# Softmax sums of a 16-head attention: taken by the exponential instructions' accumulator on ScalarE instead of by VectorE

### Which function is being tuned?

```python
q = _rmsnorm(_rope(q), q_norm_w)          # [B, 16 heads, 64 tokens, 64]
k = _rmsnorm(_rope(k), k_norm_w)          # one key head for all
mask = (cols <= rows) & (rows - cols <= WINDOW)
scores = jnp.einsum('bqgtd,bqgsd->bqgts', q, k) * scale
scores = jnp.where(mask[None, None, None], scores, NEG)
attn = jax.nn.softmax(scores, axis=-1)
out = jnp.einsum('bqgts,bqgsd->bqgtd', attn, v)
return out.transpose(0, 3, 1, 2, 4).reshape(Bx, Tx, QPG * N_KV * D_HEAD) @ wo.T
```

### What was edited?

Each exponential also gives the sum of its 64 results (`accum_out`), written to that head's column of `p_sum`. VectorE's sum and the semaphore wait behind it are gone; the reciprocals stay on VectorE, and everything else stays in its place.

```diff
@@ softmax_exp(n, h), on ScalarE
                     ins = go(p_sc[:, n % 2, at * SEQ:(at + 1) * SEQ], score_ps[h][:, q * SEQ:(q + 1) * SEQ],
                              ACT.Exp, bias=p_neg[:, n % 2, at:at + 1],
-                             scale=q_rms[c][:, j * HEADS + at:j * HEADS + at + 1])
+                             scale=q_rms[c][:, j * HEADS + at:j * HEADS + at + 1],
+                             accum_out=p_sum[:, n % 2, at:at + 1])
                 ins.then_inc(e_ready, 1)
@@ softmax_sum(n), on VectorE
                 dve.wait_ge(e_ready, 2 * n + 2)
-                order(vec.tensor_reduce(p_sum[:, n % 2], p_sc[:, n % 2].rearrange("p (h s) -> p h s", s=SEQ), AX_X, ALU.add))
-                order.wait()
                 wait_if(dve, p_ready, n - 1)
                 vec.reciprocal(p_inv[:, n % 2], p_sum[:, n % 2]).then_inc(inv_ready, 1)
```

### What does the profiler show before the change?

How to read it: one execution, slowest core, us unless ns; L and a number is a source line. 1 busy time by engine, 2 the same in 40 slices (tenths; PEclk the granted TensorE clock), 3 DMA queues, 4 the chain that set the end, 5 groups by cost and what they waited for, 6 DMA issues and landing times.

```text
span 320.5 us, 6138 instructions; the slowest of 8 cores (311.0 to 320.5 us)
## 1 busy us (share of the span) xinstructions
PE 300.1 (94%) x2243; PEld 241.7 (75%) x2243; DVE 228.3 (71%) x550; ACT 178.9 (56%) x396; POOL 147.7 (46%) x215
## 2 busy tenths in 40 slices
PE   8599999999989999999999998999999999797893
PEld 6498989898979898889998885446457767565782
DVE  2637575878789787766576798268876697857685
ACT  1367676767666767685767762112133396295350
POOL 4006467868676666635565463011243247324321
PEclk9899999999999999999999998599999599989687
DMA  6981000000000000000000000000000000000000
GB/s 124 294 246 49 2 2 0 3 0 2 0 0 3 0 3 0 0 2 0 2 2 2 0 1 2 0 2 0 2 0 2 2 2 0 2 2 0 3 0 18
DMA packets 4139, 6.21 MB, mean 19 GB/s; under 512 B 1642, under 2 KB 2880, under 8 KB 3854
## 3 DMA queue, kind: packets, MB, share of 16 engines
q1 hardware_dynamic: 4110, 5.83, 6.7%
HBM read 5.69 MB, written 0.13 MB: 18 GB/s over the span
## 4 chain that ended last, share of the span: by engine, by line
PE 60%; DVE 18%; ACT 9%; issue 6%; POOL 3%; DMA 2%; SPq 1%; POOLq 0%; DVEq 0%; ACTq 0%
PE bank L738 10%; PE bank L740 10%; PE bank L920 6%; PE bank L754 5%; PE bank L725 4%; PE bank L752 3%; PE bank L751 3%; ACT ah_h L1275 3%; PE bank L912 3%; ACT h_sb L1268 2%; DMA pT<-in_w_blocks_dram 2%; DVE y_hl L1559 2%; PE bank L716 2%; DVE ah_l L1566 2%; DVE prod L1577 2%
## 5 line engine op out<-in xcount | busy, mean ns | idle before, releaser
L1566 DVE TENSOR_TENSOR ah_l<-bank,ah_h 128x450 fp32r<-128x450 f32 (+1 forms) x88 | 53.6, 609 | 45.2 <-ACT ah_h L1275 44.3
L522 POOL TENSOR_TENSOR prod<-prod,abar 128x450 f32<-128x450 f32 (+1 forms) x44 | 45.9, 1043 | 77.0 <-ACT prod L1283 77.0
L1275 ACT ACTIVATE ah_h<-bank 128x450 fp32r<-128x450 f32 (+1 forms) x88 | 47.1, 535 | 46.9 <-PE bank L740 46.4
L738 PE MATMUL bank<-mix,h_sb 128*128 128x150 f32 x336 | 72.6, 297 | 0.0
L740 PE MATMUL bank<-mix,h_sb 97*128 97x150 f32 x336 | 70.7, 291 | 0.0
L738 PEld LDWEIGHTS bank<-mix,h_sb 128*128 128x128 f32 x336 | 56.7, 191 | 5.9 <-ACT h_sb L1268 1.4
L740 PEld LDWEIGHTS bank<-mix,h_sb 97*128 97x128 f32 x336 | 53.8, 191 | 0.0
L1268 ACT ACTIVATE h_sb<-bank 128x512 f32<-128x512 f32 (+1 forms) x86 | 49.7, 595 | 3.8 <-PE bank L725 1.6
L530 POOL TENSOR_TENSOR prod<-prod 128x444 f32<-128x444 f32 x41 | 40.1, 979 | 6.2 <-POOL prod L522 0.5
L725 PE MATMUL bank<-w_hl,y_hl 128*128 128x512 f32 (+1 forms) x86 | 38.0, 446 | 3.6 <-DVE y_hl L1559 3.6
L751 PE MATMUL bank<-ah_h,w_h 128*128 128x450 f32 (+1 forms) x88 | 36.3, 412 | 0.1
(11 more groups left out here) (260 smaller groups left out, 523.8 us busy)
## 6 DMA issues: line engine op xcount, KB each, us to landing
lat_w<-in_lat_w_dram SPq DMA_DIRECT2D x1, 1024.0 KB, 7.3
vw<-in_q_w_dram SPq DMA_DIRECT2D x1, 1024.0 KB, 8.4
rows<-in_rows_dram SPq DMA_DIRECT2D x1, 516.0 KB, 6.5
pT<-in_w_blocks_dram SPq DMA_DIRECT2D x2, 256.0 KB, 6.0
vw<-in_e_w_dram SPq DMA_DIRECT2D x1, 512.0 KB, 8.7
x_t<-in_x_dram SPq DMA_DIRECT2D x1, 281.2 KB, 6.6
p_sc<-in_mask_dram SPq DMA_DIRECT2D x1, 256.0 KB, 8.5
e_w<-in_e_w_dram SPq DMA_DIRECT2D x1, 256.0 KB, 8.6
```

Of the source, the lines that this page charges most:

```text
L522: ins = tt(nodes, nodes, abar[:].unsqueeze(1).to_broadcast([CH, width // V, V]), ALU.mult)
L738: mm(ah_ps[pair][:, at:at + 2 * V], h0_sb[:, u % 2, 0, chans], mix[:, 0], start=(q == 0), stop=False, skip_group_check=True)
L1275: go(ah_h[:, pair, 0:width], ah_ps[pair][:, 0:width], ACT.Copy).then_inc(ah_high, 1)
L1566: tt(ah_l[:, pair, 0:width], ah_ps[pair][:, 0:width], ah_h[:, pair, 0:width].bitcast(F32), ALU.subtract).then_inc(ah_ready, 1)
```

### How fast was the old version?

| what | value |
|---|---|
| median time | 322.87 us |
| the profiled execution: its time, and the span of its slowest core | 322.31 us, 320.5 us |
| spans of the eight cores | 311.0 to 320.5 us |
| granted TensorE clock of the cores, share of full | 0.942 to 0.983 |
| busy: TensorE / VectorE / ScalarE / GpSimd | 300.1 / 228.3 / 178.9 / 147.7 us |
| the chain that ended last, share of the span | PE 60%, DVE 18%, ACT 9%, issue 6%, POOL 3% |
| 64 exponentials, busy | 19.7 us, 420 ns each |

### Did it help?

The kernel now needs 0.96% more time.

The changed kernel takes 324.55 us (median of 8 executions, 324.09 to 325.07) beside 321.06 us before (median of 8, 320.17 to 323.68). The ratio is 1.0096, 95% interval 1.0064 to 1.0129, so the change costs about 3.1 us, between 2.1 and 4.1; the two medians are 3.5 us apart.

What follows compares the result with a forecast made beforehand. No single engine was taken to fill the time; the attention's chain passes between engines. Middle stage +1.5 us and last stage +3.3 us made +4.8 us, predicting 327.6 us, 8 times in 10 between 323.5 and 332.5.

Steps and rivals of the forecast that it cites:

- A read of the accumulator is an instruction of its own: Rotary attention, ScalarE: each of 64 exponentials gains a separate instruction reading an accumulator into one column.
- It costs 0.14 us: ScalarE, each accumulator read: between 0.07 us (overlapped) and 0.18 us, taken as 0.14 us for waiting on its exponential.
- Three of the four sums are on the chain: VectorE's softmax sums: first, second and last lie on the chain, so at most 3.6 us of 4.9 comes back.
- About 2 us of ScalarE's idle time and 1.2 us of the sums take part of it, so the middle stage pays 1.5 us: Blocks 0 and 1: reads add 4.5 us ahead of the norms' squares, partly absorbed, leaving +1.5 us.
- The last stage pays 3.3 us: Blocks 2 and 3: 32 reads of 0.14 us make 4.5 us, less the last sum's 1.2 us: +3.3 us.
- Slower by over 1%: Whole kernel: the outcome of a time more than 1% longer after the change, given chance 0.63.
- almost free at 0.02 us: ScalarE reads inside the overlap: 64 cost 1.3 us against 3.6 us of sums, kernel about 320.6 us; no chance of its own.

### Why the forecast had the direction right and its terms wrong

**The main cause.** Each `accum_out` is a second instruction on ScalarE, a read of the accumulator. It moves the next exponential's start from 0.295 to 0.382 us after the last one's, 0.087 us for each of 64 heads, 5.6 us in all, while of the four sums of 1.2 us that VectorE lost only the last gave anything back, 0.9 to 1.3 us. I measured the stage of blocks 0 and 1 (between the two roots of the query norms) in all four combinations of accumulator and sums: a median of 24.3 us wherever the accumulator was in, of 22.2 us wherever it was out, with the sums or without. So the accumulator costs 2.1 us there and the sums are worth nothing there. The last stage, that of blocks 2 and 3 (from the second root to the last reciprocal), is 1.9 us longer after the change (20.05 for 18.19), the last sum's return already taken off.

**The step that failed** is the price of the read, taken as 0.14 us where it is 0.087. Two more terms missed: the worth of the sums and the waits taken as slack, and TensorE's clock was not in the forecast at all. They are taken in turn.

**"A read of the accumulator is an instruction of its own": right.** The trace has 64 ACTIVATION_READ_ACCUMULATOR rows.

**"It costs 0.14 us": this term was mis-sized, it is 0.087 us.** The bounds that I drew from the copies of 256 and of 512 columns, 0.07 and 0.18 us, held it, but I put it in the middle on the ground that it must wait for its exponential. It does not show as such: the read starts 0.29 us after its exponential, within the 0.41 us that this one's row lasts. The Trainium skill, page "ScalarE: Activation LUTs", section "What ACT_TABLE_LOAD costs", gives an ACTIVATE without pointer operands 186 ns beside its columns and an overlap of 93 ns with the next; an instruction with nearly no columns would by these figures cost about 93 ns, an estimate. The trace comes near it, with 87 ns for the read, which is not itself an ACTIVATE. Over 64 heads the forecast had 9.0 us and the chip 5.6.

**"Three of the four sums are on the chain": only the last one is worth anything.** Before, the chain of waits did pass through the first two sums. With all four removed and no accumulator put in, the middle stage stayed at 22.2 us. It is held by ScalarE's own list, 32 exponentials and then the squares, which in the profile before sat idle for 1.8 us of 17.7 (0.21, 0.29 and 1.34 us). The second root started 1.02 to 1.03 us after the last of these squares in the kernel before, in the changed one and without sums or accumulator alike; VectorE, rid of its sums, only waited longer for the squares. A chain names one order of events that ended last at each step; that a piece lies on it is not yet its worth.

**"About 2 us of ScalarE's idle time and 1.2 us of the sums take part of it, so the middle stage pays 1.5 us": it pays 2.1.** The terms as given, 4.5 less 2 less 1.2, make 1.3 and not 1.5. Of the 1.8 us of idle time, the wait of 1.34 us for TensorE's queries was still there after the change (1.33 us); it moved along with the squares that come ahead of it in ScalarE's list. Only the two short waits, 0.5 us, were filled; 2.8 less 0.5 is 2.3, and the last 0.2 us was not traced. The two mistakes, a read too dear and slack too generous, pulled opposite ways: with the read at 0.087 us the forecast's own terms would have made 2.8 - 3.2 = -0.4 us here and 2.8 - 1.2 = 1.6 us in the last stage, 1.2 us together. That the sum came as near as 4.8 for 4.0 is in part luck.

**"The last stage pays 3.3 us": it pays 1.9.** 32 reads are 2.8 us; the sum gives back 1.2 and short waits between the exponentials of the kernel before close, which had cost 0.4 us (24 of them took 7.61 us, 0.42 + 23 x 0.295 is 7.2; the forecast read these 24 as back to back, and one copy ahead of them where there are two), so 1.2 us are left, which is what the accumulator for blocks 2 and 3 alone paid (19.4 for 18.2). The other 0.7 us goes with TensorE's clock, which the forecast did not have: TensorE waits 1.14 us for the longer exponentials, and behind this wait the granted clock is 0.5 (1.2 GHz; from 282 to 286 us on the slowest core). The first scores of block 3 take 1.98 us (1.68 before, 1.09 at full clock) and the values behind them 2.08 us (1.12 before), and ScalarE waits 0.58 us before its last eight exponentials. The clock fell before the change too, on four of eight cores, but for 3 us and not 6 to 7, and cost the stage 0.1 us (18.25 to 18.29 us there, 18.11 to 18.14 on three cores at full clock). With eight filler products in TensorE's wait the clock came back sooner, ScalarE did not wait, and the stage took 19.3 us instead of 20.1; so did the one core of the changed kernel where the clock came back sooner by itself.

**The sum.** Forecast 1.5 + 3.3 = 4.8 us. The stages show 2.1 + 1.9 = 4.0: reads 5.6, less 0.5 and 0.4 of waits filled, less 1.2 for the last sum, less 0.2 not traced, plus 0.7 with the clock. The measured times show 3.1 (2.1 to 4.1), and the stages' 4.0 lies at the upper end of that interval. "Slower by over 1%" was the likeliest case of the forecast; the measured 0.96% lies just under it, with an interval on both sides of 1%. Part of the forecast's 327.6 us came from its base: 322.87 us from three executions, where eight gave 321.06.

**The other side, "almost free at 0.02 us":** it would have needed reads inside the overlap and all three sums returned. The read costs 0.087 us, and one sum came back.

### What carries over to other kernels?

A sum folded into many short ScalarE instructions is paid by the instruction, 0.09 us each here, and a single VectorE reduction over all of them mostly by the element (1.21 us for the sum over 1024 columns, 0.69 us for the maximum over 512): at 64 columns and 16 heads that is 1.4 us on ScalarE against 1.2 us on VectorE. It can pay only where VectorE is short of time and ScalarE is not; no run here shows such a stage. Price a new instruction by the distance between starts, not by the duration in its row, and price a piece of the chain by asking which engine would hold the stage without it. Where a time and the stages disagree by a microsecond or two, compare the stages of all cores and the granted clock before believing the time.

### What did the runs show of the hardware that was not expected?

- The time in the experts, from the last reciprocal of the attention to the end, mostly falls near a few values, by TensorE's granted clock: 28.0 to 28.8 us where it is 1.00 in the first and the second 8 us, 29.2 to 29.3 where it is 0.79 in the second, 29.9 to 30.3 where it is 0.57, 32.4 where it is 0.57 and 0.71 in what follows. In the kernel before four of eight cores took 29.9 to 30.0 us and one took 32.5; with the accumulator for blocks 2 and 3 alone all eight took 28.0 to 28.1. So a kernel whose attention is 1.2 us longer came out faster (ratio 0.993, 2.2 us). The rest, 1.9 us shorter, accounts for the sign; the stages together make 0.7 us less, and the other 1.5 us was not traced. TensorE's first 8 us are the same in both; which shift of the work ahead brings it about was not settled.
- So the halves don't add: with the accumulator for blocks 0 and 1 alone the ratio is 0.9987 (1.0047 by the medians of all executions), for blocks 2 and 3 alone 0.993, and 1.0096 for both. The rest was 1.9 us shorter in the median in each half, and no shorter with both.
- A row's duration grows while nothing gets slower: in the changed kernel the exponentials' rows go from 0.40 to 0.56 us along a run of 32 (with three other instructions among them), with starts 0.38 us apart throughout. So part of such a row looks like time in a queue, which no run here separates. ScalarE's timeline after, near the end of that run:

```profile
264.77 0.56 ACT L1423 ACTIVATE p_sc<-bank,p_neg,q_rms 128x64 f32<-128x64 f32 x1
...
265.15 0.56 ACT L1423 ACTIVATE p_sc<-bank,p_neg,q_rms 128x64 f32<-128x64 f32 x1
```
